# A windowed attention and gated expert kernel on one core: the probabilities' half-precision part from a second exponential out of PSUM

## The chip, the cores and the metric

The kernel runs on one core of a Trainium2 chip. The metric is the device time of one execution in microseconds (us). Beside the timed runs there is one profiled execution, taken by the hardware profiler; all rows below come from it.

## What is computed

The input is a batch of 8 sequences of 512 tokens with 128 features. Each token is normalised over its features (xn). Two branches read xn: a windowed attention with 16 heads of 8 features, where a token sees itself and the 63 before it, and a mixture of 16 experts with a shared one. Cut to what matters:

```python
xn = _layernorm(x)
q, k, v = xn @ Wq.T, xn @ Wk.T, xn @ Wv.T           # 16 heads of 8
scores = einsum('bhsd,bhswd->bhsw', q, kw) / 8 ** 0.5   # a window of 64 keys
attn = softmax(where(valid, scores, -inf))
s = einsum('bhsw,bhswd->bhsd', attn, vw) @ Wo.T
g = silu(experts(xn))
out = x + s * g
```

## The kernel before

There is a first pass with the experts and the q, k and v projections, and a second pass with the attention. The change lies in the second pass alone, which begins at about 271 us of the profiled span. q, k and v are split into several bf16 parts in the first pass and written to DRAM. SyncE loads them back for the second pass, half a sequence (256 tokens, a "unit") at a time, into two stacks u = 0 and 1 (`load_stack`, L294 to L304: nine DMAs), and the values into `v_win` (`load_values`).

The second pass works on blocks of 64 query tokens, 8 blocks (k = 0 to 7) to a sequence and 64 in all; a block's 16 heads lie in two halves (h = 0, 1), and each half has one PSUM bank of 128 keys x 512 columns (8 heads by 64 queries). There are four such banks (`ps_s`, the program's bank 0 to 3), so a bank comes round again two blocks later. Every engine runs its own queue, in an order written out by hand, and waits on semaphores:

- TensorE (`step`, from L1152): in step k it makes the scores of block k (`scores`: the mask matmul L1094 and eight matmuls L1096 for each half), the value product of block k-3 (`values`, L1128 and L1129), the shift of block k-1 (`shift`, L1110: 32 small matmuls that add minus the row maximum to the scores), one piece of the output (L1139 in even steps, L1143 in odd ones), the transpose of the normalised rows of block k-4 (L1134) and the transpose of the maxima of block k (L1103). `scores` waits before each half until the exponentials of that bank, two blocks ago, have been taken (`prob_ok`).
- VectorE (`step` of its queue): the row maxima of both halves (L862), the denominator and the value sum of block k-3 (L886, L890), minus the maximum (`nm_f`, L869), the normalised rows (`o_norm`, L897), the maximum as two bf16 parts (`nm`, L875 and L879), and between them the gate or the residual (L905, L910). L897 and L879 read two operands from SBUF. The shift of the next step waits for L879.
- ScalarE (`probabilities`): for each half the exponential from the PSUM bank to a single-precision tile `prob` (L625), then two copies of the transposed output (`o_copy`, L642), then for each half a cast of `prob` to half precision, `p_hi` (L632).
- GpSimd (POOL; `half_block`, L497 to L500): the low part `p_lo` = `prob` - `p_hi` in half precision. `values` multiplies both parts.
- SyncE stores the output blocks and issues the loads. The load of stack 1 for the next sequence is behind the store of the sequence's first output block, that of stack 0 behind the store of the third; each store waits for its residual (L910).

There are four tiles each of `prob`, `p_hi` and `p_lo`. `prob` lies in `sil` and `hid` of the first pass and `p_hi` and `p_lo` lie in `work`, and by those names the rows know them: `hid<-bank` and `sil<-bank` at L625 are the exponentials, `work<-hid` and `work<-sil` at L632 the casts, and at L500 the low parts. The semaphores count halves: n is the number of a half, 2 to a block.

```python
for h in range(HALVES):                       # in scores(b, k)
    n = (b * BLOCKS + k) * HALVES + h
    wait(pe, prob_ok, n - SBANKS + 1)
```

Of the kernel before, what the change touches and what calls it, by code (L numbers as in the profile page):

```python
# [35 lines left out]
BLOCKS = SEQ // BLK  # L36
HALVES = 2
# [16 lines left out]
PBUFS = 4  # L54
# [6 lines left out]
def build(nc, x, wq, wk, wv, wo, gate_k, gate_b, w_gate, w_up, w_down, sw_gate, sw_up, sw_down, out):  # L61
    f32, f32r = mybir.dt.float32, mybir.dt.float32r
    bf16, f16 = mybir.dt.bfloat16, mybir.dt.float16
    ALU, ACT, AX = mybir.AluOpType, mybir.ActivationFunctionType, mybir.AxisListType
# [5 lines left out]
    with ctx:  # L70
# [3 lines left out]
        def sem(name):  # L74
            return ctx.enter_context(nc.semaphore(name))

        def wait(eng, s, v):

            if isinstance(v, int) and v <= 0:
                return  # L80
            eng.wait_ge(s, v)
# [78 lines left out]
        prob = sil + hid[0:2]  # L160
        p_hi, p_lo = ([work[:, at + p * SEQ // 2:at + (p + 1) * SEQ // 2].bitcast(f16) for p in range(PBUFS)]
                      for at in (4 * SEQ, 6 * SEQ))
# [12 lines left out]
        ps_s, ps_pv, ps_o, ps_mx = bank[0:SBANKS], bank[4:6], bank[6], bank[7]  # L175
# [28 lines left out]
        prob_ok, phi_ok, plo_ok, pv_ok = sem("prob_ok"), sem("phi_ok"), sem("plo_ok"), sem("pv_ok")  # L204
# [151 lines left out]
        def _(pool):  # L356
# [139 lines left out]

            def half_block(n, k):  # L497
                pool.wait_ge(phi_ok, n + 1)
                wait(pool, pv_ok, n - PBUFS + 1)
                nc.gpsimd.tensor_tensor(p_lo[k], prob[k][:, :], p_hi[k], ALU.subtract).then_inc(plo_ok, 1)  # L500
            for k in range(PBUFS):
                half_block(k, k)
            with pool.Fori(1, BATCH * HB // PBUFS) as i:
                for k in range(PBUFS):
                    half_block(i * PBUFS + k, k)
# [3 lines left out]
        def _(act):  # L509
# [93 lines left out]
            for c in range(ALL_CHUNKS):  # L603
                b, f = divmod(c, CHUNKS)
# [15 lines left out]
            def probabilities(b, j, first):  # L620
                for h in range(HALVES):
                    n, at = (b * BLOCKS + j) * HALVES + h, (j * HALVES + h) % PBUFS
                    act.wait_ge(shift_ok, n + 1)
                    wait(act, plo_ok, n - PBUFS + 1)
                    nc.scalar.activation(prob[at][:, :], ps_s[at][:, :], ACT.Exp).then_inc(prob_ok, 1)  # L625
                if not (first and j < O_LAG - 1):
                    o_copy(b, j - O_LAG + 1)
                for h in range(HALVES):
                    n, at = (b * BLOCKS + j) * HALVES + h, (j * HALVES + h) % PBUFS
                    act.wait_ge(prob_ok, n + 1)  # L630
                    wait(act, pv_ok, n - PBUFS + 1)
                    nc.scalar.copy(p_hi[at], prob[at][:, :]).then_inc(phi_ok, 1)  # L632

            def o_copy(b, j):

                act.wait_ge(ot_ok, b * BLOCKS + j + 1)
                if j % 2 == 0:
                    wait(act, att_ok, (b - 1) * TILES + j // 2 + 1)
                at = j % BLOCKS * BLK
                for h in range(2):  # L640
                    rows = slice(h * BLK, (h + 1) * BLK)
                    last = nc.scalar.copy(o_t[rows, at:at + BLK], ps_pv[j % 2][rows, rows])  # L642
                last.then_inc(otc_ok, 1)

            def seq(b, first):
                for j in range(BLOCKS):
                    probabilities(b, j, first)
# [555 lines left out]
```

## Time and profile before

| | us |
|---|---|
| median of 3 runs | 507.58 (506.58 to 509.31) |
| profiled execution | 508.45 |
| its span, from the first to the last instruction | 506.7 |
| busy in the span: TensorE matmul | 423.0 (83%) |
| VectorE | 367.7 (73%) |
| GpSimd | 322.9 (64%) |
| ScalarE | 294.2 (58%) |

The shares are averages over both passes. Matmuls are pipelined, so a busy TensorE need not be at its peak. In the timeline a row is one instruction or several in a row of one kind: start and length in us, engine, line, operation, the tiles written and read, their shapes and how many. What stands in brackets is the idle time ahead of the row and what ended it.

### The profile page before, as it was taken

How to read it: one execution, taken by the hardware profiler on the slowest of the kernel's cores; microseconds unless marked ns; L12 is line 12 of the kernel's file. 1: busy time of each engine (PE TensorE's matmuls, PEld its weight loads, DVE VectorE, ACT ScalarE, POOL GpSimd, SP SyncE). 2: the span in 40 equal slices, each digit the busy share in tenths (PEclk: the TensorE clock that was granted, in tenths of full speed). 3: DMA queues.
4: the chain of work that ended last, by engine and by line, in shares of the span. 5: the costliest groups of instructions: out<-in, count | busy, mean ns of one | idle time of the engine just before them, and what ended most of it. 6: DMA issues, size and time to landing. Idle time of an engine off the chain costs nothing.

```text
span 506.7 us, 15645 instructions
## 1 busy us (share of the span) xinstructions
PE 423.0 (83%) x5468; PEld 331.3 (65%) x5468; DVE 367.7 (73%) x945; ACT 294.2 (58%) x621; POOL 322.9 (64%) x289
## 2 busy tenths in 40 slices
PE   2817697959799999999999398878988797988885
PEld 2705576847567777777776376767766676767663
DVE  6795764598845555656566398987979797979883
ACT  4332233533556565656656287776877686867773
POOL 7853733545599985666567466774767575766753
PEclk9965877998899999999999799998989898989995
DMA  7620000012111212147023726676475757675600
GB/s 182 168 80 0 1 0 3 0 32 63 31 33 37 73 50 63 43 90 163 32 63 62 90 64 115 111 106 120 71 127 81 114 99 117 99 115 83 113 5 23
DMA packets 61600, 37.04 MB, mean 73 GB/s; under 512 B 8384, under 2 KB 61568, under 8 KB 61568
## 3 DMA queue, kind: packets, MB, share of 16 engines
q1 hardware_dynamic: 61568, 36.63, 37.9%
q8 instruction: 17, 0.28, 0.3%
q14 instruction: 15, 0.12, 0.1%
HBM read 24.85 MB, written 11.77 MB: 72 GB/s over the span
## 4 chain that ended last, share of the span: by engine, by line
PE 42%; DVE 22%; SPq 10%; DMA 10%; issue 9%; POOL 4%; ACT 1%; DVEq 1%; POOLq 0%; ACTq 0%
PE bank L953 10%; PE bank L954 10%; PE bank L955 10%; DMA q_stack<-q_scr 9%; SPq L303 5%; DVE mx L862 4%; SPq L299 3%; PE bank L1044 2%; PE bank L1110 2%; POOL h_lo L465 2%; PE bank L1094 2%; PE bank L1096 1%; DVE o_sum L890 1%; DMA g_t<-in_L_ffn_sw_up 1%; POOL head_row L410 1%
## 5 line engine op out<-in xcount | busy, mean ns | idle before, releaser
L465 POOL TENSOR_TENSOR h_lo<-hid,h_hi 128x512 fp32r<-128x512 f32 x72 | 92.6, 1290 | 82.1 <-ACT h_hi L597 80.9
L500 POOL TENSOR_TENSOR work<-hid,work 128x512 f16<-128x512 f32 x64 | 72.8, 1158 | 52.0 <-PE bank L1129 35.8
L862 DVE TRANSPOSE_TENSOR_REDUCE mx<-bank 128x16 f32<-128x512 f32 x128 | 84.6, 697 | 24.6 <-PE bank L1096 22.0
L842 DVE TENSOR_TENSOR sil<-sil,bank 128x512 f32<-128x512 f32 x64 | 44.0, 687 | 67.8 <-PE bank L955 51.7
L500 POOL TENSOR_TENSOR work<-sil,work 128x512 f16<-128x512 f32 x64 | 72.9, 1159 | 27.5 <-ACT work L632 15.8
L592 ACT ACTIVATE sil<-bank 128x512 f32<-128x512 f32 x72 | 43.0, 597 | 59.0 <-PE bank L955 58.4
L1110 PE MATMUL bank<-nm,head_row 128*128 128x32 bf16 x2048 | 62.1, 178 | 6.0 <-DVE nm L879 5.0
L1094 PE MATMUL bank<-ident_q,mask_t 128*128 128x512 bf16 x112 | 44.8, 400 | 22.8 <-DMA q_stack<-q_scr 22.3
L1110 PEld LDWEIGHTS bank<-nm,head_row 128*128 128x128 bf16 x2048 | 56.2, 97 | 8.9 <-DVE nm L879 7.5
L625 ACT ACTIVATE hid<-bank 128x512 f32<-128x512 f32 x64 | 34.7, 595 | 41.8 <-PE bank L1110 41.4
L597 ACT CAST h_hi<-hid 128x512 fp32r<-128x512 f32 x72 | 44.1, 612 | 11.8 <-DVE hid L840 6.8
L845 DVE TENSOR_TENSOR hid<-sil,bank 128x512 f32<-128x512 f32 x64 | 44.0, 687 | 5.0 <-PE bank L1044 2.8
L625 ACT ACTIVATE sil<-bank 128x512 f32<-128x512 f32 x64 | 34.7, 595 | 16.8 <-PE bank L1110 13.7
L1128 PE MATMUL bank<-v_win,work 128*128 128x50 bf16 x512 | 37.4, 190 | 2.4 <-POOL work L500 1.3
L953 PE MATMUL bank<-h_hi,dn_hi 128*128 128x512 f32 x72 | 37.6, 523 | 1.4 <-POOL h_lo L465 1.3
L1129 PE MATMUL bank<-v_win,work 128*128 128x50 bf16 x512 | 37.2, 188 | 1.6 <-issue 1.6
L632 ACT CAST work<-hid 128x512 f16<-128x512 f32 x64 | 36.4, 616 | 0.7
L632 ACT CAST work<-sil 128x512 f16<-128x512 f32 x64 | 36.4, 616 | 0.7
L1128 PEld LDWEIGHTS bank<-v_win,work 128*128 128x128 f16 x512 | 31.5, 99 | 3.5 <-ACT work L642 2.7
L1129 PEld LDWEIGHTS bank<-v_win,work 128*128 128x128 f16 x512 | 31.5, 99 | 1.7 <-issue 1.7
L890 DVE TENSOR_REDUCE o_sum<-bank 128x128 f32<-128x384 f32 x64 | 31.9, 498 | 0.0
L1096 PEld LDWEIGHTS bank<-q_stack,shared 128*128 128x128 bf16 x512 | 24.9, 103 | 9.2 <-issue 2.4
(203 smaller groups left out, 1118.8 us busy)
## 6 DMA issues: line engine op xcount, KB each, us to landing
v_win<-v_scr SPq DMA_DIRECT2D x32, 200.0 KB, 3.9
q_stack<-q_scr SPq DMA_DIRECT2D x96, 64.0 KB
v_scr<-v_tok SPq DMA_DIRECT2D x8, 400.0 KB, 2.7
q_scr<-qk_part SPq DMA_DIRECT2D x24, 128.0 KB, 2.5
k_scr<-qk_part SPq DMA_DIRECT2D x24, 128.0 KB, 2.4
x_all<-in_L_attn_x SPq DMA_DIRECT2D x8, 256.0 KB, 4.0
out_x<-work SPq DMA_DIRECT2D x32, 64.0 KB, 1.9
k_stack<-k_scr SPq DMA_DIRECT2D x8, 240.0 KB
```

Source lines behind the costliest of these rows:

```text
L465: nc.gpsimd.tensor_tensor(h_lo[h][:, :], hid[h][:, :], h_hi[h][:, :].bitcast(f32), ALU.subtract).then_inc(hlo_ok, 1)
L500: nc.gpsimd.tensor_tensor(p_lo[k], prob[k][:, :], p_hi[k], ALU.subtract).then_inc(plo_ok, 1)
L625: nc.scalar.activation(prob[at][:, :], ps_s[at][:, :], ACT.Exp).then_inc(prob_ok, 1)
L632: nc.scalar.copy(p_hi[at], prob[at][:, :]).then_inc(phi_ok, 1)
L862: nc.vector.tensor_reduce(mx[k % 2][:, h * 2 * POS:(h + 1) * 2 * POS], ps_s[(k * HALVES + h) % SBANKS][:, :].rearrange("p (n q) -> p n q", ...
L953: mm(dst, a_hi, b_hi, start=start, stop=False)
L954: mm(dst, a_hi, b_lo, start=False, stop=False)
L955: return mm(dst, a_lo, b_hi, start=False, stop=stop)
L1094: mm(dst[:, :], mask[:, :], ident_q[:, :, :].rearrange("r h q -> r (h q)"), start=True, stop=True)
L1110: last = mm(ps_s[(k * HALVES + h) % SBANKS][:, cols], head_row[:, h * 2 * POS + row, :], nm[k % 2][:, :], start=False, stop=True, skip_gro ...
L1128: mm(dst, p_hi[at][:, cols], v, start=True, stop=False)
L1129: last = mm(dst, p_lo[at][:, cols], v, start=False, stop=True)
```

## The change

```diff
@@ def half_block(n, k):   (GpSimd)
                 pool.wait_ge(phi_ok, n + 1)
+                pool.wait_ge(prob_ok, n + 1)
                 wait(pool, pv_ok, n - PBUFS + 1)
                 nc.gpsimd.tensor_tensor(p_lo[k], prob[k][:, :], p_hi[k], ALU.subtract).then_inc(plo_ok, 1)
@@ def probabilities(b, j, first):   (ScalarE)
                 for h in range(HALVES):
                     n, at = (b * BLOCKS + j) * HALVES + h, (j * HALVES + h) % PBUFS
                     act.wait_ge(shift_ok, n + 1)
+                    wait(act, pv_ok, n - PBUFS + 1)
+                    nc.scalar.activation(p_hi[at], ps_s[at][:, :], ACT.Exp).then_inc(phi_ok, 1)
                     wait(act, plo_ok, n - PBUFS + 1)
                     nc.scalar.activation(prob[at][:, :], ps_s[at][:, :], ACT.Exp).then_inc(prob_ok, 1)
                 if not (first and j < O_LAG - 1):
                     o_copy(b, j - O_LAG + 1)
-                for h in range(HALVES):
-                    n, at = (b * BLOCKS + j) * HALVES + h, (j * HALVES + h) % PBUFS
-                    act.wait_ge(prob_ok, n + 1)
-                    wait(act, pv_ok, n - PBUFS + 1)
-                    nc.scalar.copy(p_hi[at], prob[at][:, :]).then_inc(phi_ok, 1)
```

Per half block, ScalarE now takes the exponential of the PSUM bank into the half-precision tile `p_hi` and then the same exponential of the same bank into the single-precision tile `prob`; the cast from `prob` to `p_hi` is gone. The output copies come behind all four exponentials. GpSimd waits for both tiles.

## Rows read from the trace of the kernel before

**Rows 1.** The page: the span; busy us (share of it) xinstructions of each engine.
```profile
span 506.7 us, 15645 instructions
...
PE 423.0 (83%) x5468; PEld 331.3 (65%) x5468; DVE 367.7 (73%) x945; ACT 294.2 (58%) x621; POOL 322.9 (64%) x289
```

**Rows 2.** The waits, 290 to 480 us: waiter <- releaser: total us, times, longest.
```profile
PE bank L1094 <- DMA q_stack<-q_scr: 14.8, 6, 3.8
...
PEld bank L1103 <- DVE mx L862: 11.6, 41, 0.4
```

**Rows 3.** The timeline of TensorE's matmuls in one step and the start of the next.
```profile
375.04 0.95 PE L1110 MATMUL bank<-nm,head_row 128*128 128x32 bf16 x32
...
376.09 0.27 PE L1103 MATMUL bank<-ident,mx 128*32 128x128 f32 x1
376.36 0.39 PE L1094 MATMUL bank<-ident_q,mask_t 128*128 128x512 bf16 x1
...
376.84 0.39 PE L1094 MATMUL bank<-ident_q,mask_t 128*128 128x512 bf16 x1
...
377.71 0.95 PE L1110 MATMUL bank<-nm,head_row 128*128 128x32 bf16 x32
...
378.92 0.27 PE L1103 MATMUL bank<-ident,mx 128*32 128x128 f32 x1
```

**Rows 4.** The timeline of ScalarE in the same step.
```profile
375.70 1.08 ACT L625 ACTIVATE sil<-bank 128x512 f32<-128x512 f32 x2 [0.84 <-POOL work L500]
376.67 0.42 ACT L642 COPY work<-bank 64x64 f32<-64x64 f32 x2
377.11 1.14 ACT L632 CAST work<-sil 128x512 f16<-128x512 f32 x2
```

**Rows 5.** Groups by line, 290 to 480 us: count | busy us, mean ns | idle before.
```profile
L632 ACT CAST work<-sil 128x512 f16<-128x512 f32 x56 | 31.9, 616 | 0.7
L625 ACT ACTIVATE sil<-bank 128x512 f32<-128x512 f32 x56 | 30.4, 595 | 13.8 <-PE bank L1110 10.8 <-POOL work L500 2.9
```

**Rows 6.** The timeline of TensorE: around the pass's first load, and the last shift.
```profile
288.76 0.61 PE L1094 MATMUL bank<-ident_q,mask_t 128*128 128x512 bf16 x1 [7.51 <-DMA q_stack<-q_scr]
...
291.14 1.03 PE L1110 MATMUL bank<-nm,head_row 128*128 128x32 bf16 x32
...
494.07 1.04 PE L1110 MATMUL bank<-nm,head_row 128*128 128x32 bf16 x32
```

**Rows 7.** The timeline of VectorE and POOL in that step and the next.
```profile
376.61 0.32 DVE L897 TENSOR_TENSOR o_norm<-o_sum,o_rec 128x128 f32<-128x128 f32 x1
...
376.93 0.27 DVE L910 TENSOR_TENSOR work<-bank,x_all 128x128 f32<-128x128 f32 x1
377.23 0.18 DVE L879 TENSOR_TENSOR nm<-nm_f,nm 32x32 bf16<-32x32 f32 x1
...
377.89 2.28 POOL L500 TENSOR_TENSOR work<-sil,work 128x512 f16<-128x512 f32 x2 [1.11 <-PE bank L1129]
...
379.44 0.87 DVE L897 TENSOR_TENSOR o_norm<-o_sum,o_rec 128x128 f32<-128x128 f32 x1
...
380.56 2.27 POOL L500 TENSOR_TENSOR work<-hid,work 128x512 f16<-128x512 f32 x2 [0.40 <-ACT work L632]
380.62 1.13 DVE L879 TENSOR_TENSOR nm<-nm_f,nm 32x32 bf16<-32x32 f32 x1
```

**Rows 8.** The chain of waits around one load: start, us, what.
```profile
411.47 0.21 DVE work L910
...
419.06 5.87 DMA q_stack<-q_scr
424.93 0.12 issue
425.05 0.39 PE bank L1094
```

**Rows 9.** Stretches: length, busy of PE, PEld, DVE, ACT, POOL, granted clock, DMA.
```profile
422.00:425.00 3.00, 0.47 (x3) 0.10 (x1) 1.75 (x8) 2.15 (x6) 2.32 (x4) 1.00 0.94 194
425.00:432.00 7.00, 6.85 (x144) 5.74 (x145) 4.97 (x14) 3.74 (x9) 2.86 (x3) 0.76 0.70 91
320.80:324.20 3.40, 2.21 (x62) 1.84 (x58) 3.34 (x7) 1.80 (x5) 2.69 (x3) 1.00 0.67 90
```

## The prediction

> **What bounds the kernel now.** The change touches only the second pass, the attention. I read its waits first [rows 2]: there TensorE's score matmuls wait for the DMA that reloads a q and k stack, six times and 14.8 us in all (3.8 us at worst), and its maximum transpose (L1103) waits 41 times, at most 0.4 us, for VectorE's row maximum. So most steps are bound by VectorE, and once per batch a step is bound by a load. ScalarE is busy 294.2 us of the span of 506.7 [rows 1]: its total decides nothing, its place in a loop may.
>
> Then the timeline of one step, chosen because here TensorE waits for nothing but ScalarE [rows 3, 4]. Call the first shift matmul (L1110), at 375.04, time 0. The two exponentials start at +0.66 and end at +1.74. The second score bank's mask matmul (L1094) goes at 376.84, or +1.80, 0.06 after the second exponential has released that bank. The next shift goes at 377.71, +2.67. The reader should see the loop: shift, exponentials, second score bank, value product, next shift. It takes 2.67 us, and of that 0.87 is TensorE's work after the bank is free. Other steps are slower only because something else is later.
>
> The yardstick is the mean step. The first shift after the pass's first load is at 291.14, the last at 494.07 [rows 6]: 202.93 us for 60 steps (seven batches of eight and the last four of the first batch), 3.38 us each, load waits and other stalls included. The four steps ahead of 291.14 end in a load wait of 7.51 us [rows 6], which swallows any lengthening of theirs.
>
> **The change, part by part.** *Removed:* two casts per block from SBUF, 0.616 us alone [rows 5], which sit behind the copies of the output (L642), after the bank is released. Their going shortens nothing on the loop. *Added:* two exponentials per block that write half precision from PSUM. The operation with that output type is not in the trace. Its nearest rows are the single-precision exponential from the same bank, 0.595 us alone and 1.08 for a pair [rows 4, 5], so the second adds 1.08 - 0.595 = 0.49; and the cast that writes half precision, 0.616 alone and 1.14 a pair, so 0.52. Below, the bound is half of the 0.49, should half the output bytes count; above it is 0.52. I take 0.49, since it is the same function from the same place.
>
> *Moved:* the increment that releases a score bank (prob_ok) now follows the second exponential of each half. With four in a row the last ends at 0.66 + 3 x 0.49 + 0.595 = +2.73, the second score bank starts at +2.79, and the next shift goes at 2.79 + 0.87 = **+3.66**. (By the loop: 2.67 + 2 x 0.49 = 3.65, which I use.) Queued behind that wait on TensorE are the value product, the shift, the output and both transposes; ScalarE and VectorE wait for the shift and the scores in turn, which is the loop just summed. The first bank is free at 0.66 + 0.49 + 0.595 + 0.06 = +1.80, where today it goes at +1.32, so TensorE also stands before it; that wait is contained in the longer one.
>
> The Trainium skill (ScalarE: Activation LUTs, section on what ACT_TABLE_LOAD costs) gives an activation 186 ns and 0.833 ns per column, alike for both widths, with about 93 ns of overlap between neighbours. For 512 columns my estimate from it is 0.52 a piece; the step would be 3.71 and the sum below 3.6 us higher. The rows' 0.49 is for this very pair.
>
> *The added waits.* ScalarE's wait for pv_ok ahead of the first exponential costs nothing: for block j it wants the values of block j-2, which TensorE runs ahead of shift j in its own queue, and shift j is what ScalarE waits for anyway. Were that cover gone, all four exponentials and the copies behind them would be late by the same amount. POOL's extra wait for prob_ok costs nothing either: the low part is read three blocks later. The wait for plo_ok concerns a low part two blocks old. POOL needs 2.28 us a block [rows 7] and has 3.65. The output copies (0.42 a pair [rows 4]) now come last, ending near 2.73 + 0.42 = 3.15, and the value product of the next step needs them at 2.79 + 0.45 = 3.24; the spacing of the banks when neither waits I estimate as 0.45 from 376.84 - 376.36 = 0.48 here. It holds, but narrowly; a miss costs about 0.1 a step.
>
> *What is late next.* A load's issues follow the store of a residual. In the chain of waits the residual ends at 411.47 + 0.21 = 411.68 and the load lands at 419.06 + 5.87 = 424.93 [rows 8]: 13.25 us. In an odd step the residual (L910) ends at 376.93 + 0.27 = 377.20, +2.16 [rows 7], so the stack is there at about +15.4. The score that wants it comes four steps and 1.80 later: 4 x 3.65 + 1.80 = +16.4. So the longer step covers the load, and the 2 to 4 us that most batches lose to it today go. This is why the loss is not 60 times the difference to 2.67. One load took longer (the wait of 3.8), so I leave 1.5 us for such leftovers and other stalls.
>
> *Sum.* 60 x 3.65 = 219.0, and 1.5, less 202.93: **+17.6 us**. The tail behind 494.07 I leave as it is: low parts start sooner there, output copies later (about 1 us either way). The profiled execution took 508.45, of which 506.7 are the span, so it becomes 526.0; the median of the runs shown, 507.58, lies 0.87 lower, which gives **525**.
>
> **The rivals.**
>
> *VectorE gets stuck behind POOL.* In one step o_norm (L897) took 0.87 us instead of 0.32 and ended 0.14 after POOL's pair of low parts, and nm (L879) took 1.13 instead of 0.18 and ended with the first operation of POOL's next pair [rows 7]: these operations wait while POOL's runs. After the change POOL starts with the first half's single-precision exponential: 1.74 + 0.16 (from the cast's end, 377.11 + 0.616, to POOL's start at 377.89) = +1.90. o_norm must start before that. The maximum transpose comes at 376.09, +1.05, in this step, and at 378.92, 1.21 after its shift, in the next [rows 3]; o_norm follows 0.52 behind (376.61), so at +1.57 or +1.73, ahead by 0.17 to 0.33. nm then waits to about +3.1, which still precedes 3.65. If POOL wins, o_norm ends near +3.2, nm is issued 0.31 later and waits for POOL's second half to about +4.24, and shift goes at +4.3, and VectorE, now later, loses again. All steps: (4.3 - 3.38) x 60 = +55, **562**; half of them: 545. The Trainium skill (SBUF — State Buffer, section on its two separate sides) calls it an exclusive lock on a shared pair of ports, taken by whoever starts first; that is the same order question. Chance 0.16.
>
> *TensorE's clock falls.* TensorE now stands about half a microsecond ahead of each score bank. After a wait of about 2.5 us for a load the mean granted clock was 0.76 over 7 us, so part of that at 1.2 GHz; a stretch with TensorE busy for 2.21 us of 3.40 kept 1.00, that is 2.4 GHz [rows 9], which speaks against it. If half the steps ran at the lower clock, the 0.87 of matmul work would double there: 0.43 x 60 = 26 on top, **551**. The Trainium skill (TensorE: Matmul & The Clock Gate, section on psum-queue depth-cycling) tells of a kernel whose short idles between groups made the clock swing; no run here yet shows that. Chance 0.07.
>
> *Not slower.* The turning point is a mean step of 3.38, that is 0.135 off each of the four exponentials' shares or 0.27 off the two new ones: they would have to cost under 0.36 instead of 0.49. At half cost (0.25) the step is 3.17, the load again comes too late by 15.4 - 4 x 3.17 - 1.56 = 1.2 us per batch, and 60 x 3.17 + 7 x 1.2 = 198.6, so 4 less than now: **503**. The cast that writes the same half-precision tile costs no less than an exponential [rows 5], which speaks against. Chance 0.05.
>
> *The loads stay late.* If DMA traffic pushes each landing 2 us later, seven waits of 1 us and the slower clock behind them add some 8 us: 533. Chance 0.08. That the change does not do what it says I see no way to: the order of ScalarE's queue is written out.
>
> **How the numbers follow.** The forecast has 0.64. Its own range: steps of 3.60 to 3.72 (60 x 0.12 = 7 us), leftovers of 0 to 4 and the tail's 1: 519 to 533. The range of 516 to 550 adds the late loads, most of the lower-clock case and the mixed half of the POOL case, and leaves out the full POOL case and half cost. About 0.5% is what a measurement of this kernel can tell from no change; slower by more than that: 0.95 (all but the case of half cost), faster: 0.04, same: 0.01.
>
> **What the new profile would show.** Right: four activations in a row per block, about 0.49 apart; score matmuls released by ScalarE in every step; shifts about 3.65 apart; the loads' waits nearly gone; granted clock at 1.00 through the pass; nm lengthened but not what shift waits for. Wrong: shifts 4.3 apart with nm as their releaser (the lock), a clock below 1.00 between loads, half-precision exponentials well under 0.595, or load waits as long as now.

## The result and the profile after

The changed kernel took 572.43 us (median of 4, 570.91 to 574.69), beside 507.08 for the kernel before on the same chip: a ratio of 1.135, 95% interval 1.128 to 1.141. The direction was forecast; the time lies outside the range of 516 to 550, and above the 562 of the rival in which VectorE gets stuck behind POOL. Ratios and intervals, here and below, leave out runs more than 1.5% above the fastest of their kernel.

The yardstick first, the timeline of TensorE as in [rows 6]: the first shift (now L1108) behind the pass's first load, and the last one.

```profile
288.80 1.03 PE L1108 MATMUL bank<-nm,head_row 128*128 128x32 bf16 x32
...
558.69 1.03 PE L1108 MATMUL bank<-nm,head_row 128*128 128x32 bf16 x32 [0.52 <-DVE nm L877]
```

The 60 steps between them take 269.89 us, 4.50 each, where they took 3.38. They alone explain 60 x 1.116 = 67 us; the first of these shifts came 2.3 us earlier than in the kernel before (288.80 against 291.14), and the profiled spans differ by 571.1 - 506.7 = 64.4.

Who waited for whom from 290 to 545 us (compare [rows 2]):

```profile
PEld bank L1108 <- DVE nm L877: 40.1, 53, 1.1
PE bank L1108 <- DVE nm L877: 34.3, 51, 1.0
...
PE bank L1092 <- ACT hid L628: 10.2, 29, 0.4
```

In the whole view no line names a load any more: the longer step covers them, as forecast. TensorE does wait for ScalarE ahead of its score banks, as forecast. But the shift has a wait of its own, in nearly every step, for the low part of nm, which the forecast had at none.

One step, the timeline of all engines, to be read against [rows 3, 4, 7]:

```profile
401.28 0.97 PE L1108 MATMUL bank<-nm,head_row 128*128 128x32 bf16 x32 [0.63 <-DVE nm L877]
401.96 0.60 ACT L626 ACTIVATE work<-bank 128x512 f16<-128x512 f32 x1 [2.10 <-PE bank L1108]
402.45 0.59 ACT L628 ACTIVATE sil<-bank 128x512 f32<-128x512 f32 x1
402.62 0.28 PE L1101 MATMUL bank<-ident,mx 128*32 128x128 f32 x1
402.93 0.60 ACT L626 ACTIVATE work<-bank 128x512 f16<-128x512 f32 x1
403.24 0.27 DVE L895 TENSOR_TENSOR o_norm<-o_sum,o_rec 128x128 f32<-128x128 f32 x1
403.26 2.37 POOL L501 TENSOR_TENSOR work<-sil,work 128x512 f16<-128x512 f32 x2 [2.09 <-ACT sil L628]
403.41 0.62 ACT L628 ACTIVATE sil<-bank 128x512 f32<-128x512 f32 x1
403.43 1.12 DVE L873 CAST nm<-nm_f 32x32 bf16<-32x32 f32 x1
403.88 0.43 ACT L640 COPY work<-bank 64x64 f32<-64x64 f32 x2
404.08 0.39 PE L1092 MATMUL bank<-ident_q,mask_t 128*128 128x512 bf16 x1 [0.36 <-ACT sil L628]
...
404.78 0.90 DVE L877 TENSOR_TENSOR nm<-nm_f,nm 32x32 bf16<-32x32 f32 x1
405.74 0.92 PE L1108 MATMUL bank<-nm,head_row 128*128 128x32 bf16 x30 [0.63 <-DVE nm L877]
```

Take 401.28 as 0. The four exponentials start 0.48 to 0.49 apart and end at 404.03, +2.75; the second score bank goes at 404.08, +2.80. Forecast: +2.73 and +2.79. Up to here the sum holds. POOL starts at +1.98. o_norm is in front of it by 0.02 us and is not lengthened. Next in VectorE's queue is the cast of nm to its high part (L873, L875 before), issued 0.17 us into POOL's first half. It takes 1.12 instead of 0.16 and ends at 404.55. The low part L877, issued at 404.78 into POOL's second half, ends at 405.68, 0.05 behind POOL (403.26 + 2.37 = 405.63). The shift goes at 405.74: a step of 4.46, where the loop of exponentials and banks would have let it go at +3.67.

It is so from the first step of the pass on, before there is any o_norm: the cast is issued 0.22 us into POOL's first half and the low part loses the second.

```profile
274.34 2.26 POOL L501 TENSOR_TENSOR work<-sil,work 128x512 f16<-128x512 f32 x2 [2.13 <-ACT sil L628]
274.56 0.97 DVE L873 CAST nm<-nm_f 32x32 bf16<-32x32 f32 x1
275.56 1.08 DVE L877 TENSOR_TENSOR nm<-nm_f,nm 32x32 bf16<-32x32 f32 x1
```

In 6 of the 57 steps from 288.80 to 545, o_norm too waited for POOL (it took 1.04 to 1.23 us). Then it lost the first half and the cast the second, and the low part came free; these six steps took 4.57 to 4.84. With them the mean is 4.50, where 4.45 to 4.50 is usual.

The Trainium skill (SBUF — State Buffer, section Who interferes with whom) states that a cast, too, may take the port pair that VectorE shares with GpSimd, that an operation with two SBUF inputs contends with a GpSimd operation reading SBUF, and that whoever issues first blocks the other to its end. The two rows of 1.12 and 0.90 agree.

### The profile page after: what moved, and what is told of

Same layout as the page of the kernel before. It is cut to its first block, busy times and chain, and to the rows that moved or that the text cites. A ratio compares the mean times of both kernels' runs of the same rounds, so it can differ in the third digit from the quotient of the medians.

```text
span 571.1 us, 15555 instructions
## 1 busy us (share of the span) xinstructions
PE 429.8 (75%) x5405; PEld 331.7 (58%) x5468; DVE 459.1 (80%) x945; ACT 282.7 (49%) x621; POOL 329.3 (58%) x289
## 4 chain that ended last, share of the span: by engine, by line
PE 37%; DVE 21%; issue 14%; ACT 6%; POOL 4%; DMA 1%; SPq 1%; DVEq 1%; ACTq 0%; POOLq 0%
PE bank L951 8%; PE bank L952 7%; PE bank L953 7%; PE bank L1108 5%; DVE nm L877 4%; DVE mx L860 4%; DVE nm L873 4%; ACT hid L628 2%; ACT work L626 2%; PE bank L1092 2%; PE bank L1042 2%; DVE o_sum L888 2%; POOL h_lo L465 2%; DMA q_stack<-q_scr 1%; PE bank L1094 1%
## 5 line engine op out<-in xcount | busy, mean ns | idle before, releaser
L626 ACT ACTIVATE work<-bank 128x512 f16<-128x512 f32 x128 | 76.9, 601 | 138.8 <-PE bank L1108 138.8
L501 POOL TENSOR_TENSOR work<-sil,work 128x512 f16<-128x512 f32 x64 | 76.0, 1207 | 68.8 <-ACT sil L628 68.8
L1108 PE MATMUL bank<-nm,head_row 128*128 128x32 bf16 x2048 | 62.3, 178 | 37.6 <-DVE nm L877 37.5
L1108 PEld LDWEIGHTS bank<-nm,head_row 128*128 128x128 bf16 x2048 | 55.9, 97 | 44.3 <-DVE nm L877 43.9
L593 ACT ACTIVATE sil<-bank 128x512 f32<-128x512 f32 x72 | 43.0, 597 | 58.3 <-PE bank L953 57.7
L873 DVE CAST nm<-nm_f 32x32 bf16<-32x32 f32 x64 | 70.6, 1103 | 0.1
L877 DVE TENSOR_TENSOR nm<-nm_f,nm 32x32 bf16<-32x32 f32 x64 | 53.3, 833 | 2.0
L1092 PEld LDWEIGHTS bank<-ident_q,mask_t 128*128 128x128 bf16 x112 | 10.8, 96 | 49.3 <-ACT hid L628 25.5
L1094 PE MATMUL bank<-q_stack,shared 128*128 128x64 bf16 x512 | 26.6, 197 | 16.5 <-ACT sil L628 6.2
L628 ACT ACTIVATE sil<-bank 128x512 f32<-128x512 f32 x64 | 38.7, 605 | 0.0
L628 ACT ACTIVATE hid<-bank 128x512 f32<-128x512 f32 x64 | 38.7, 605 | 0.0
L1092 PE MATMUL bank<-ident_q,mask_t 128*128 128x512 bf16 x57 | 23.6, 413 | 18.8 <-ACT hid L628 10.6
L1094 PE MATMUL bank<-q_stack,k_stack 128*128 128x64 bf16 x512 | 26.3, 196 | 12.6 <-ACT sil L628 7.0
```

What stands on the lines that cost most here:

```text
L626: nc.scalar.activation(p_hi[at], ps_s[at][:, :], ACT.Exp).then_inc(phi_ok, 1)
L873: nc.vector.tensor_copy(nm[k % 2][0:HALF_ROWS, :], nm_f[:, :]).then_inc(nmhi_ok, 1)
L877: nc.vector.tensor_tensor(nm[k % 2][LO_ROW:LO_ROW + HALF_ROWS, :], nm_f[:, :], nm[k % 2][0:HALF_ROWS, :], ALU.subtract).then_inc(nm_ok, 1)
L1092: mm(dst[:, :], mask[:, :], ident_q[:, :, :].rearrange("r h q -> r (h q)"), start=True, stop=True)
L1094: last = mm(dst[:, pos * BLK:(pos + 1) * BLK], k_stack[u][:, head, at:at + 2 * BLK], q_stack[u][:, head, at:at + BLK], start=False, stop=T ...
L1108: last = mm(ps_s[(k * HALVES + h) % SBANKS][:, cols], head_row[:, h * 2 * POS + row, :], nm[k % 2][:, :], start=False, stop=True, skip_gro ...
```

## The experiments

Theory L says that VectorE's operations on nm wait out POOL's two halves and that this is all of the loss beyond the forecast. Its rival R says that the exponentials and the bank's release make the step of 4.46 by themselves. All ratios are to the kernel before on the same chip (its medians were 507 to 512 us). A step in which VectorE waits for POOL in this way is called locked below.

| run | us | ratio (95%) | mean of the 60 steps, us |
|---|---|---|---|
| changed kernel | 572.4 | 1.135 (1.128 to 1.141) | 4.50 |
| e1: POOL waits for both halves | 522.6 | 1.031 (1.022 to 1.039) | 3.65 |
| e2: nm_f in PSUM | 523.4 | 1.030 (1.022 to 1.038) | 3.66 |
| e3: high part of nm from PSUM | 523.3 | 1.032 (1.025 to 1.039) | 3.67 |
| e11: second copy ahead of o_norm | 593.4 | 1.162 (1.152 to 1.172) | 4.83 |
| e12: second copy ahead of the low part | 531.6 | 1.052 (1.033 to 1.070) | 3.77 |
| e9: e2, loads first | 521.4 | 1.020 (1.011 to 1.029) | 3.65 |
| before, e4: casts ahead of the copies | 525.4 | 1.032 (1.023 to 1.042) | 3.69 |
| before, e7: e4, nm_f in PSUM | 523.0 | 1.030 (1.022 to 1.037) | 3.67 |
| before, e10: copies between the casts | 522.7 | 1.027 (1.020 to 1.035) | 3.69 |
| before, e5: nm_f in PSUM | 499.6 | 0.987 (0.976 to 0.997) | 3.21 |
| before, e6: loads first | 484.9 | 0.947 (0.938 to 0.956) | 3.01 |
| before, e8: nm_f in PSUM, loads first | 482.6 | 0.954 (0.943 to 0.964) | 2.97 |

The last column is the time between the same two shifts as above, in the profiled execution.

**e1: POOL starts later.**

```diff
 def half_block(n, k):
     pool.wait_ge(phi_ok, n + 1)
-    pool.wait_ge(prob_ok, n + 1)
+    pool.wait_ge(prob_ok, n + 2 - k % 2)
```

> The changed kernel, with GpSimd's low part of the first half waiting for the exponentials of both halves, so that it starts about 1 us later in the step. Theory L (VectorE's two operations on nm each wait out one of GpSimd's low parts): nm is ready before GpSimd starts, the step falls from 4.46 to the loop's 3.65 to 3.7 us, and the time to 522 to 530. Theory R (four exponentials ahead of the bank's release and what hangs on them set the step of 4.46 by themselves): GpSimd's start does not matter, 568 to 575.

Measured: 522.6 us. One wait more on POOL, which now starts 2.89 us behind the shift instead of 1.98, and 50 us are gone. The groups by line of VectorE from 290 to 505 us:

```profile
L895 DVE TENSOR_TENSOR o_norm<-o_sum,o_rec 128x128 f32<-128x128 f32 x59 | 15.9, 270 | 0.2 <-issue 0.2
L877 DVE TENSOR_TENSOR nm<-nm_f,nm 32x32 bf16<-32x32 f32 x59 | 10.7, 181 | 1.8
...
L873 DVE CAST nm<-nm_f 32x32 bf16<-32x32 f32 x59 | 9.6, 163 | 0.0
```

and the same lines of the changed kernel, from 290 to 545 us:

```profile
L873 DVE CAST nm<-nm_f 32x32 bf16<-32x32 f32 x57 | 64.0, 1123 | 0.0
...
L877 DVE TENSOR_TENSOR nm<-nm_f,nm 32x32 bf16<-32x32 f32 x57 | 47.2, 827 | 1.8
...
L895 DVE TENSOR_TENSOR o_norm<-o_sum,o_rec 128x128 f32<-128x128 f32 x57 | 20.6, 361 | 0.2 <-issue 0.2
```

The third number behind the bar is the mean in ns. All three operations are at their bare length in e1. R falls.

**e2: nm's source in PSUM.**

```diff
-nm_f = sb("nm_f", [HALF_ROWS, BLK // 2], f32)
+nm_f = ps_mx[0:HALF_ROWS, P:P + BLK // 2]
```

> The changed kernel, with nm_f, the single-precision minus maximum, kept in PSUM instead of SBUF, so that the cast and the low part of nm read one operand from PSUM each; GpSimd starts as in the changed kernel. Theory L: neither waits for GpSimd, steps of 3.65 to 3.7 us, 522 to 530 (about 540 if o_norm, which still reads two operands from SBUF, now meets GpSimd's first half). Theory R: 568 to 575.

Measured: 523.4. POOL starts as early as in the changed kernel here (1.97 us behind the shift), and the cast and the low part take 173 and 180 ns in the mean all the same. The low part runs inside POOL's first half in every step. The cast mostly goes just ahead of POOL, but where it came behind, it did not wait either:

```profile
293.01 2.37 POOL L501 TENSOR_TENSOR work<-hid,work 128x512 f16<-128x512 f32 x2 [7.81 <-ACT hid L628]
293.17 0.17 DVE L873 CAST nm<-bank 32x32 bf16<-32x32 f32 x1
293.37 0.18 DVE L877 TENSOR_TENSOR nm<-bank,nm 32x32 bf16<-32x32 f32 x1
```

So it is where their operands lie that counts, not when POOL runs as such.

**e3: only the cast replaced.**

```diff
-nc.vector.tensor_copy(nm[k % 2][0:HALF_ROWS, :], nm_f[:, :]).then_inc(nmhi_ok, 1)
+nc.vector.tensor_reduce(nm[k % 2][0:HALF_ROWS, :], ps_mx[0:HALF_ROWS, 0:P]
+                        .rearrange("h (c q) -> h q c", c=4), AX.X, ALU.max, negate=True).then_inc(nmhi_ok, 1)
```

> The changed kernel, with only the high part of nm taken from PSUM (a second reduction of the same maxima, rounded to bf16) in place of the cast from SBUF; the low part still reads two operands from SBUF. Theory L with the cast as the missing piece of the prediction: the high part no longer waits, the low part is issued during GpSimd's first half and waits for its end alone, about 3.2 us after the shift, so steps of 3.65 to 3.7 and 522 to 530. If the low part alone is enough to lose GpSimd's second half: above 560. Theory R: 568 to 575.

Measured: 523.3. The groups of VectorE, 290 to 505 us:

```profile
L878 DVE TENSOR_TENSOR nm<-nm_f,nm 32x32 bf16<-32x32 f32 x59 | 47.1, 798 | 1.8
...
L873 DVE TENSOR_REDUCE nm<-bank 32x32 bf16<-32x128 f32 x59 | 16.1, 273 | 0.0
```

This is the state that the prediction described: the low part still waits (it takes 0.80 us in the mean instead of 0.18), but only for POOL's first half, and that costs nothing. The cast ahead of it was the missing piece. A late step heals here: from 288.19 to 292.55 o_norm lost POOL's first half (1.14 us) and the step took 4.36, the next took 3.59.

**e11 and e12: only the low part relieved.** In both, a second copy of minus the maximum is reduced into PSUM for the low part alone, and the cast still reads SBUF. In e11 the copy stands behind the first one, in e12 directly ahead of the low part.

```diff
+nc.vector.tensor_reduce(nm_p, ps_mx[0:HALF_ROWS, 0:P].rearrange("h (c q) -> h q c", c=4), AX.X, ALU.max, negate=True)...
...
-nc.vector.tensor_tensor(nm[k % 2][LO_ROW:LO_ROW + HALF_ROWS, :], nm_f[:, :], nm[k % 2][0:HALF_ROWS, :], ...
+nc.vector.tensor_tensor(nm[k % 2][LO_ROW:LO_ROW + HALF_ROWS, :], nm_p, nm[k % 2][0:HALF_ROWS, :], ...
```

> The changed kernel, with a second copy of minus the maximum, in PSUM, read by the low part of nm alone; the cast to its high part still reads SBUF (VectorE gets one more reduction of about 0.26 us). Theory L as the two waits in series: the cast waits for the end of GpSimd's first low part, about 3.2 us after the shift, the low part of nm then does not wait for the second, and shift goes at about 3.75 us; 524 to 534. If the cast's wait alone cost the whole loss: above 560.

Measured: 593.4, slower than the changed kernel. My expectation of 524 to 534 missed. VectorE and POOL in one step:

```profile
406.51 0.28 DVE L870 TENSOR_REDUCE bank<-bank 32x32 f32<-32x128 f32 x1
406.53 2.37 POOL L502 TENSOR_TENSOR work<-hid,work 128x512 f16<-128x512 f32 x2 [2.48 <-ACT hid L629]
406.70 1.18 DVE L898 TENSOR_TENSOR o_norm<-o_sum,o_rec 128x128 f32<-128x128 f32 x1
...
407.81 1.12 DVE L876 CAST nm<-nm_f 32x32 bf16<-32x32 f32 x1
...
409.16 0.18 DVE L880 TENSOR_TENSOR nm<-bank,nm 32x32 bf16<-32x32 f32 x1
```

The added reduction, 0.2 us on the queue, put o_norm 0.17 behind POOL's start. o_norm now lost the first half and the cast the second, and the relieved low part came last, free but late: a step of 4.83. This is the rival of the prediction with o_norm as the first loser, as forecast there; the second loser is the cast, not the low part. The number alone would have spoken for the other branch of the expectation, that the cast's wait makes the whole loss (above 560); the trace shows that o_norm's wait came on top.

> The changed kernel again with a second copy of minus the maximum in PSUM for the low part of nm alone, but this copy is made behind the gate or residual, directly ahead of the low part, so that nothing is added ahead of o_norm and the cast. Series of two waits (theory L): o_norm and the cast stand as in the changed kernel, the cast waits for GpSimd's first half to about 3.3 us after the shift, the added reduction and the low part run without a wait, shift at about 3.95 to 4.05; 536 to 548. If the cast's wait alone cost the whole loss: above 565. If VectorE is made so late that o_norm loses its place too, as in the run with the copy ahead of o_norm: above 580.

Measured: 531.6, with runs from 528 to 554, and below what was expected. VectorE, POOL and the shifts of an early step and of a late one:

```profile
295.47 0.97 PE L1113 MATMUL bank<-nm,head_row 128*128 128x32 bf16 x32
...
297.38 2.46 POOL L503 TENSOR_TENSOR work<-hid,work 128x512 f16<-128x512 f32 x2 [1.41 <-ACT hid L630]
297.43 0.27 DVE L900 TENSOR_TENSOR o_norm<-o_sum,o_rec 128x128 f32<-128x128 f32 x1
297.63 1.12 DVE L875 CAST nm<-nm_f 32x32 bf16<-32x32 f32 x1
...
299.43 0.96 PE L1113 MATMUL bank<-nm,head_row 128*128 128x32 bf16 x32 [0.21 <-DVE nm L882]
...
405.71 0.27 DVE L900 TENSOR_TENSOR o_norm<-o_sum,o_rec 128x128 f32<-128x128 f32 x1
405.91 0.16 DVE L875 CAST nm<-nm_f 32x32 bf16<-32x32 f32 x1
405.95 2.27 POOL L503 TENSOR_TENSOR work<-hid,work 128x512 f16<-128x512 f32 x2 [1.39 <-ACT hid L630]
```

In the early step the cast is issued 0.25 us behind POOL's start and waits out its first half, and the next shift follows 3.96 behind the one before it (295.47 to 299.43), the step that the expectation gave. So the cast's wait alone costs some 0.3 us a step, not the whole loss. In the late one the cast is issued 0.04 us before POOL and does not wait; from 349 us on nearly all steps take 3.65 to 3.71. The same code has both states: a VectorE that is late makes the shift late and so stays late, one that is on time stays on time. The late state ended with one slow step of TensorE: from 340.97 to 345.30 the granted clock was 0.67, and the shift went only at 345.30, with no wait for the low part, which was done at 344.87. By then VectorE had caught up, and in the next step its cast was issued 0.04 us ahead of POOL. Such small margins are rough: in the changed kernel an o_norm recorded 0.08 us behind POOL's start (step from 333.77) did not wait.

**e4, e7, e10: the kernel before, with POOL made to start earlier.** No second exponential here. In e4 the casts stand ahead of the output copies, in e10 the copies stand between the two casts; e7 is e4 with nm_f in PSUM. The diff is that of e10; in e4 the two added lines stand behind the loop and without `h == 0`.

```diff
-                if not (first and j < O_LAG - 1):
-                    o_copy(b, j - O_LAG + 1)
                 for h in range(HALVES):
...
                     nc.scalar.copy(p_hi[at], prob[at][:, :]).then_inc(phi_ok, 1)
+                    if h == 0 and not (first and j < O_LAG - 1):
+                        o_copy(b, j - O_LAG + 1)
```

> The kernel before, with one exponential per half and its casts, but the casts ahead of the output copies, so that GpSimd's low parts start about 0.43 us earlier, at about 2.4 us after the shift; the score bank is released as before. Theory L: the low part of nm, which came at 2.83, now falls behind GpSimd's start and waits to about 3.6; steps of about 3.65, 518 to 527, slower than before without any second exponential. Theory R: the bank's release is untouched, so 505 to 509.

> The run with the casts ahead of the output copies, with nm_f moved to PSUM. In that run's trace shift stood 0.06 us behind the low part of nm, but the value product ahead of it had also waited for the output copies (38.4 us in all). If GpSimd against nm alone made its loss (theory L): 502 to 509. If the late output copies hold the value product back by as much (theory C): steps of about 3.5, 512 to 523.

> The kernel before, with the output copies between the two casts: GpSimd's first low part starts early, as with the casts ahead of the copies, while the output copies come some 0.5 us earlier than there. nm_f stays in SBUF. Theory L: the low part of nm still falls behind GpSimd's start, steps of about 3.6, 517 to 527. Theory C: the copies are hardly late, steps of about 3.0, 505 to 514.

Measured: 525.4, 523.0 and 522.7. e4 gave the number that theory L wanted, yet e7, where nm does not wait for POOL, is no faster. Its waits:

```profile
PE bank L1128 <- ACT work L642: 44.4, 55, 0.9
```

The value product waits for the output copies, which e4 had moved to the end of ScalarE's queue: theory C, that the late output copies hold the value product back, holds for e7. In e10 the copies are earlier and the lock is back:

```profile
PE bank L1110 <- DVE nm L879: 19.1, 54, 0.5
```

There the low part takes 1003 ns in the mean, and the shift waits for it in 54 steps. So two delays of about the same size lie side by side behind the order of the casts, and either alone costs some 3%. Had e4 stood alone, its right number would have been read as proof of the lock.

**e5, e6, e8, e9: the loads and the kernel before.**

```diff
-store(b, 0)
 if not last:
     load_stack(b + 1, 1, (b + 1) * HB)
+store(b, 0)
```

and likewise `load_stack(b + 1, 0, ...)` ahead of `store(b - 1, 2)`.

> The kernel before, with nm_f in PSUM alone. Theory L: the few steps in which the low part of nm ran into GpSimd (four in the profiled execution, 1.2 us each) lose that wait, so 500 to 506, a gain near what can be measured. Theory R: no operation on nm ever waits for GpSimd to any effect, 505 to 509.

> The kernel before with only the stack loads issued ahead of the stores. If the waits for loads and the slow clock behind them are worth what the first combined run showed beyond nm_f in PSUM (about 17 us): 486 to 495. If the two gains hang together: near 500 or near 483.

> The kernel before with nm_f in PSUM, and with each stack load issued ahead of the output store that stands before it in the queue now, so that it begins when its scores are done and not when a residual is. A load then starts about 3 us earlier. If the load waits are paid in full, as the prediction had it, the 14.8 us of them and the slow clock behind them go: 482 to 492. If something else is late by as much at that point: 500 to 506.

> The changed kernel with nm_f in PSUM and the stack loads issued ahead of the stores. If the longer step covers the loads, as the prediction said, starting them 3 us earlier is worth nothing: 520 to 526, as with nm_f in PSUM alone. If load waits are still paid: 505 to 515.

Measured: 499.6, 484.9, 482.6 and 521.4. In e8 one wait for a load is left of the six in [rows 2]:

```profile
PE bank L1094 <- DMA q_stack<-q_scr: 0.6, 1, 0.6
```

Loads issued some 3 us (one step) earlier are worth some 5% to the kernel before, and nothing to the relieved changed kernel (e9 beside e2: mean steps 3.65 and 3.66). That is the prediction's statement that the longer step covers the loads, shown from both sides. e6 came out just below its 486 to 495. e6 and e8 beat both kernels; between the two their intervals tell no difference. e5's gain of 1.3% is small beside its interval, which ends just below 1, and in e8 it does not come on top of e6's.

## Why the prediction was wrong, by its steps

- *The loop of four exponentials and the bank's release: +3.66.* Held: e1, e2 and e3 have mean steps of 3.65 to 3.67, and the sum for such a step was 525, where they took 522.6 to 523.4. The half-precision exponential, not in the trace before, takes 0.601 us in the mean, the single-precision one 0.595 before, and they start 0.48 to 0.49 apart; the estimate of 0.52 from the Trainium skill (ScalarE: Activation LUTs, What ACT_TABLE_LOAD costs) was too long.
- *The added waits at nothing, the copies that hold narrowly.* Held in the changed kernel. e7 shows that in another order the same copies do set the step.
- *The loads are covered.* Held (no load wait in the profile after from 290 to 545; at the forecast step, e1 has one of 1.2 us, within the 1.5 that were left for such; e9).
- *"nm then waits to about +3.1, which still precedes 3.65."* **This step failed.** I asked of two operations whether POOL's start catches them, o_norm and the low part, because those were lengthened in [rows 7], and did not ask it of the cast between them. In the kernel before it did not wait for POOL (0.162 us in the mean). In the changed kernel it is issued behind o_norm and loses POOL's first half, and the low part then loses the second, ending at +4.40 instead of +3.1. With the cast out of it (e3), the sentence comes true.
- *o_norm ahead of POOL by 0.17 to 0.33.* Right only for a VectorE that is on time: in e2 o_norm goes at +1.57 or +1.73 and POOL at +1.97. In the changed kernel it was 0.02 in the step above. I took TensorE as the limit of the maximum transpose, at +1.05 or +1.21. That holds where nm is early (e1: 366.92 - 365.86 = 1.06). Where nm is late the row maxima begin with the shift, and the transpose stands at 402.62 - 401.28 = +1.34, as late as VectorE makes it. The margin belonged to the state that it was to prove. In that state the cast, 0.2 behind o_norm, is ahead of POOL as well (e12, late). No execution of the changed kernel was seen to hold it: its four runs took 571 to 575.
- *The chance of 0.16 for the lock.* The mechanism was right, its price a little low (4.3 a step, where 4.46 is usual and 4.50 the mean), its first loser wrong in most steps: it was the cast, and o_norm in 6 of 57. The chance was too small, as the margin was taken from the state without the lock and the cast was left out.
- *The clock.* As a cause the rival of the lower clock falls: the step of 4.46 above ran at a granted clock of 1.00. And TensorE's standing ahead of the score banks did not bring the clock down: e1 stands ahead of both score banks in nearly every step and kept a granted clock of 1.00 through the pass.

```profile
291.00:508.00 217.00, 157.80 (x4040) 133.83 (x4099) 177.07 (x534) 139.52 (x359) 134.06 (x118) 1.00 0.55 89
```

The columns are those of [rows 9]. The sign "1.00 through the pass" did not hold in the changed kernel itself (0.97, see the end).

## What to carry to other kernels

Before an operation on GpSimd is moved in time, list every VectorE operation that then falls into it, with where its operands lie: those that take all they read from SBUF may wait to its end (casts too), those with a source in PSUM did not. A margin must be worked out in the state in which the operation is late, not only in the one in which it is on time, because a loop can hold either, as e12 did. And an experiment that gives the expected number has shown its cause only when the wait named in its trace is the one the theory names.

## What was not expected

That a cast, with one operand, waits as well. As the rival in the prediction assumed for the low part, VectorE's waiting operation goes in between two operations that GpSimd has back to back: the cast ends at 404.55 in a POOL row of two that runs from 403.26 to 405.63. So one waiting operation loses one half of the pair, and two in a row lose both.

The lower level of the clock returns with long steps, without any wait for a load. Mean granted clock in the changed kernel and in e11, as above:

```profile
293.00:554.00 261.00, 178.84 (x3972) 141.17 (x4030) 256.54 (x523) 135.92 (x348) 137.89 (x117) 0.97 0.42 74
```

```profile
293.00:574.00 281.00, 206.78 (x4031) 151.92 (x4031) 274.54 (x582) 135.98 (x348) 136.90 (x117) 0.88 0.44 68
```

With steps of 4.50 it was 0.97, with 4.83 it was 0.88, so part of the stretch ran at 1.2 GHz instead of 2.4. It costs little. Two neighbouring steps of e11 took the same time at clocks of 0.54 and 1.00:

```profile
317.39:322.24 4.85, 4.55 (x71) 3.53 (x71) 4.52 (x11) 2.34 (x6) 2.31 (x2) 0.54 0.41 109
322.24:327.08 4.84, 3.17 (x69) 2.27 (x70) 4.78 (x11) 2.34 (x6) 2.37 (x2) 1.00 0.01 2
```

In the changed kernel the four steps of 4.84 ran at 0.81 to 0.82; in them o_norm came late, behind POOL. Against 4.46 they cost 1.5 us in all.
